# Taps before strip in each round of batch 0's warp

## The diff under test

In the loop over batch 0's four pairs of blocks, the taps of a pair are listed first and one strip of batch 1 behind them. All engines take their order from this list. The strips' numbers, buffers and semaphore counts stay.

```diff
             with eng.Fori(0, SB // 4) as it:
                 for i in range(2):
                     n = JB + 1 + i
+                    yield "taps", 0, it * 2 + i
                     yield "strip", 1, it * 2 + (i + 1), it * 2 + n, n % 2, it + n // 2
-                    yield "taps", 0, it * 2 + i
             yield "project", 0
```

## The program it belongs to

```python
# x: (2, 1024, 256) f32; per batch a shift and an angle
ix = ((yp / h * 2.0) + 1.0) * 0.5 * (w - 1)   # xp, yp: the rotated and shifted grid
iy = ((xp / w * 2.0) + 1.0) * 0.5 * (h - 1)
out = (gather(iy0, ix0) * (wy0 * wx0) + gather(iy0, ix1) * (wy0 * wx1)
       + gather(iy1, ix0) * (wy1 * wx0) + gather(iy1, ix1) * (wy1 * wx1))
# attention on the warped image
Q, K, V = out @ WQ + bQ, out @ WK + bK, out @ WV + bV
A = softmax(where(causal, Q @ K.T / sqrt(16), -1e5))
x = x + (A @ V) @ WO + 16 * bO
x = x + ffn(stencil(x))                       # 8 experts, top 2
```

## Where the time went without the edit

| what | value |
|---|---|
| median of 3 runs | 995.91 us (990.0 to 998.49) |
| profiled execution, its own time | 987.82 us |
| span of its trace | 985.7 us |
| busy: PE, DVE, ACT, POOL | 74%, 52%, 37%, 31% |
| DMA engines busy, 75 to 88 us | 0.95, 303 GB/s |
| 100 to 125 us | 0.85, 283 GB/s |
| 125 to 150 us | 0.92, 308 GB/s |
| 162 to 174 us | 0.74, 240 GB/s |
| 190 to 206 us | 0.72, 265 GB/s |
| granted TensorE clock, 100 to 150 us | 0.57 |

### One profiled run, no edit

How to read it: one execution, slowest core, us unless ns; L and a number is a source line. 1 busy time by engine, 2 the same in 40 slices (tenths; PEclk the granted TensorE clock), 3 DMA queues, 4 the chain that set the end, 5 groups by cost and what they waited for, 6 DMA issues and landing times.

```text
span 985.7 us, 13623 instructions
## 1 busy us (share of the span) xinstructions
PE 727.0 (74%) x4035; PEld 436.0 (44%) x4035; DVE 514.3 (52%) x1052; ACT 360.5 (37%) x912; POOL 309.7 (31%) x292
## 2 busy tenths in 40 slices
PE   0440121637687889888999958997779999999993
PEld 0440111223333433534445413774447777676662
DVE  6435555688566674758787741656323333333331
ACT  0213233361475735364654546121222222222221
POOL 1103444785688814000100051206211111122121
PEclk9865555776899999999999988998899999999998
DMA  7999798779835015989400032957679999899971
GB/s 231 302 247 331 262 315 273 274 242 295 235 112 190 23 50 180 331 270 343 170 31 15 2 118 84 339 163 244 178 246 303 305 292 292 289 370 314 293 199 17
DMA packets 136206, 216.13 MB, mean 219 GB/s; under 512 B 10357, under 2 KB 102058, under 8 KB 135978
## 3 DMA queue, kind: packets, MB, share of 16 engines
q1 hardware_dynamic: 114808, 150.78, 46.8%
q0 software_dynamic: 16784, 61.51, 20.3%
q10 hardware_dynamic: 4546, 3.08, 1.0%
HBM read 160.87 MB, written 56.37 MB: 220 GB/s over the span
## 4 chain that ended last, share of the span: by engine, by line
PE 53%; DVE 17%; DMA 11%; issue 6%; ACT 4%; another core or an unknown queue 4%; POOL 4%; SPq 1%; ACTq 0%; POOLq 0%; DVEq 0%
PE psum L1503 13%; PE psum L1487 13%; DVE arena L1734 6%; PE psum L1428 6%; PE psum L1257 5%; PE psum L1442 4%; DMA arena<-table,tap_col 4%; PE psum L1494 3%; DMA table<-arena 3%; DMA arena<-qk_rows 2%; ACT arena L1180 2%; PE psum L1391 1%; PE psum L1270 1%; DVE arena L1767 1%
## 5 line engine op out<-in xcount | busy, mean ns | idle before, releaser
L1180 ACT ACTIVATE arena<-psum 128x512 f32<-128x512 f32 (+3 forms) x384 | 170.9, 491 | 146.4 <-PE psum L1447 92.9
L1734 DVE TENSOR_REDUCE arena<-psum 128x2 f32<-128x1024 f32 (+2 forms) x192 | 176.2, 954 | 65.0 <-PE psum L1263 47.5
L1229 ACT ACTIVATE arena<-psum,b_cols 128x128 f32<-128x128 f32 x312 | 84.7, 382 | 267.1 <-PE psum L1494 245.3
L1503 PE MATMUL psum<-arena 128*128 128x256 f32 x624 | 142.9, 382 | 13.3 <-ACT arena L1229 13.3
L1487 PE MATMUL psum<-arena 128*128 128x512 f32 x312 | 141.4, 596 | 1.9 <-issue 1.8
L1257 PE MATMUL psum<-arena 96*128 96x512 bf16 (+3 forms) x384 | 107.5, 345 | 36.8 <-DMA arena<-qk_rows 18.1
L1442 PE MATMUL psum<-arena 99*128 99x512 bf16 (+3 forms) x384 | 114.8, 337 | 24.7 <-ACT arena L1180 18.3
L1503 PEld LDWEIGHTS psum<-arena 128*128 128x128 f32 x624 | 116.8, 192 | 29.4 <-issue 14.8
L2050 DVE COPY arena<-psum 128x1024 f32<-128x1024 f32 x39 | 47.8, 1225 | 93.7 <-PE psum L1487 93.1
L1428 PE MATMUL psum<-arena 128*32 128x512 f32 (+3 forms) x768 | 84.7, 514 | 0.5 <-ACT arena L1180 0.5
L1026 POOL DMA_INDIRECT results<-arena,home x23 | 36.4, 1581 | 153.2 <-DVE arena L2070 101.7
(11 more groups left out here) (215 smaller groups left out, 984.0 us busy)
## 6 DMA issues: line engine op xcount, KB each, us to landing
arena<-L_ffn_W SPq DMA_DIRECT2D x78, 1024.0 KB
pairs_x<-zeros SPq DMA_DIRECT2D x4, 4160.0 KB, 26.0
arena<-qk_rows SPq DMA_DIRECT2D x16, 768.0 KB, 8.1
table<-arena SPq DMA_DIRECT2D x20, 384.0 KB, 10.8
qk_rows<-arena SPq DMA_DIRECT2D x16, 384.0 KB, 5.1
arena<-pairs_x SPq DMA_DIRECT2D x39, 130.0 KB
qk_rows<-arena SPq DMA_DIRECT2D x16, 256.0 KB, 5.2
padded<-arena SPq DMA_DIRECT2D x2, 1328.0 KB
```

Source lines behind the costliest of these rows:

```text
L1180: nc.scalar.activation(probs[at % 2][h][:, q0:512], banks[turn % SCORE_BANKS][:, q0:512], ACT.Exp, scale=DH ** -0.5).then_inc(exp_done, 1)
L1229: ins = nc.scalar.activation(hidden_t[:, f], banks[3 + f // 4][:, (f % 4) * P:(f % 4 + 1) * P], ACT.Relu, bias=b1_cols[:, bass.ds(e, 1), f])
L1503: ins = t_.matmul(banks[5][:, 0:D], hidden_t[:, f], w2_slot[u][:, f], start=f == 0, stop=f == FC - 1)
L1734: return v.reduce_max(part[:, 2 * pair:2 * pair + 2, qb], psum[:, first:first + 2, 0:keys], AX_X)
```

## On the chip

New time over old: 1.0126, so slower.

The changed kernel takes 1009.36 us (median of 10, 998.95 to 1010.82) against 996.62 us before (989.33 to 1006.56): a ratio of 1.0126, 95% interval 1.0088 to 1.0163. The profiled execution's own time is 1009.26 us, its span 1007.1 us. The prediction was 1002 us, range 991 to 1014, with "within 1%" as the likeliest case. The time lies in the range, and the likeliest case is not the one that came: the measured 1.3% is more than 1%, though the interval reaches to 0.9%.

The account below looks back on a forecast made before the run. It took batch 0's rounds as bound by two table gathers, their hats and sums, with DMA engines 85 to 92% busy. A delay of about 8.5 us less 2 for the stack load gave +6 to +7: 1002 us, range 991 to 1014.

Parts of the forecast that it names:

- within 1%: Whole kernel: time within 1% of before, chance 0.56, against 0.07 for faster and 0.37 for slower by over 1%.
- the mechanism at the back: Behind the last taps: last strip exposed 5 us, store from near 182, 9 us to the gather, which starts near 191.
- the same shift: GpSimd's fourth late gather: gather 18 us late, 9.2 us of waiting ahead, so it follows the shift of about 8.5 us.
- the delay of the projection: Q/K projection: late hat near 194 to 195 stalls later chunks, stores, stack load and first scores by about 8.5 us.
- the worst case: Strongest way to end clearly slower: store takes 12 us, nothing saved in front, late gathers collide with Q/K stores, 1013 us.
- the saving in front: Ahead of batch 0's first taps: band and strip store leave, 4 us saved, taps end near 177 instead of 181.
- the stack load: Load behind the Q/K stores: with fewer late gathers beside it, gives 2 us back.
- the store's full 12 us: Last strip's store: in the slower case it takes 12 us to the waiting gather, where the estimate was 9.

Follow-up runs that it names:

- the front half of the change alone: Strips shifted in front but the last strip ahead of the last taps again, against the kernel before: 994.81 us against 998.58, ratio 0.999.

## Looking back

### Why the cost was twice what the prediction had, though inside its range

**The main cause.** The last strip of batch 1 now follows the last taps, so its store is done later, and with it the first late gather starts at 192.0 instead of 173.5 us. The late gathers move 4.7 MB. Before, they ran under the end of the taps and the start of the projection and were mostly over when the first Q/K store went out; now they run beside the stores of the first four projection chunks. ScalarE puts the eight chunks of Q and K into four buffers in turn, so it can read chunk 5 only when chunk 1's stores have landed. The first Q/K stores land 10.9 us after issue instead of 3.1 (medians of three), and chunk 5 waits 11.7 us for them instead of 3.8. The first attention score comes 12 us later, and the kernel takes 12.7 us more.

Three runs show it. The kernel before, with no strip moved and only that gather held back by 14 us, lost 9.1 us and had stores of 11.7 us. In it, in the changed kernel and in one with only the last strip moved, the eighth chunk came 26.6 to 27.3 us behind the first late gather, wherever the strip was. And the changed kernel with the gathers held until the first stack load was done, and the late hat moved behind the chunks, had stores of 3.1 us again and read its eighth chunk 21.4 us after the last copy of the taps, where it otherwise takes 38.3 (and before 25.2). With only the front of the order changed, the gather began 7.0 us later than before, and the stretch from the last copy to the first score stayed at 68.6 us (69.9 before): that much delay was free.

This agrees with the Trainium skill, "DMA: Bandwidth & Descriptors", section "Queues, rings and completion order": each DMA engine takes turns between the queue rows that have work, a packet at a time, so a store and a gather that are in flight together share the engines. The 3.1 against 10.9 us are this case's measure of sharing; that it goes by turns is not isolated by any run.

**Right: the mechanism at the back.** The prediction said that a strip, its store and behind it the late gather would be exposed. It put the gather near 191 us and ScalarE's late hat at 194 to 195; measured were 192.02 and 195.80. Inside, two terms missed and cancelled, which is luck: the store was issued at 185.1, not 182, because the last taps did not end sooner, and it needed 6.9 us to the gather that waits for it, not 9. It also said that GpSimd, with 9.2 us of waiting before the fourth late gather, would follow the same shift. That gather came 12.1 us later with 8.7 us of waiting left, as everything else. With only the last strip moved, the stretch from last copy to first score was 82.0 us, with the whole change 82.2, before 69.9.

**Mis-sized: the delay of the projection, forecast at 8.5 us, measured at 12.7.** I took the wait for the hat as what the later chunks carry on. It was right for the fourth chunk: 199.44 instead of 191.28, 8.2 us. But the fifth came 16.1 us later and the eighth 12.7. What the fifth chunk waited for was a store slowed by the gathers. The prediction moved these gathers into the stretch of the stores (0.8 MB a chunk) by its own reckoning, and had their collision only as a part of the worst case. With the hat moved out from between the chunks, the first six came sooner and the eighth didn't (219.4 against 218.9).

That the eighth chunk came 12.7 us later and not 16.1 has its own reason in the traces. Before, VectorE was busy for all of the 16 us from 190 to 206, slowed by GpSimd's multiplies beside it (the last section), and the store that chunk 8 waits for went out only when VectorE was done with chunk 4. After, VectorE was busy for 5.6 of these 16 us, and from chunk 5 to chunk 8 it took 6.2 us instead of 9.7.

**Mis-sized: the saving in front, forecast at 4 us, measured at 0.4.** The prediction took 2 MB of band and strip traffic at some 300 GB/s out of the stretch ahead of the first taps and counted over half of it. The first taps were issued 2.4 us sooner, but their first block's hats started only 0.4 us sooner (86.86 instead of 87.22) and the second pair 0.4 us sooner. (Over three traces with each order of the stages, the means are 2.0 us for the first taps and 0.6 us for the second pair.) In the trace the DMA engines' share from 72 to 97 us fell from 0.93 to 0.79: the room was there and the gathers didn't use it. Why not is left open; no run isolates it. With the front half of the change alone the kernel took 994.81 us against 998.58, a ratio of 0.999 with an interval from 0.9947 to 1.0034, in which both nothing and the 4 us have room.

**Mis-sized, small: the stack load, forecast to give 2 us back.** This is the load of the stored Q and K rows for attention. From its issue to VectorE's first maximum over scores it took 16.3 us instead of 17.1.

The sum, by first score: 12.7 for the projection, less 0.7 for the stack load, makes 12.0. The forecast's sum was 8.5 less 2, or 6 to 7. Of the 5.5 us between them, 4.2 are the projection's delay and 1.3 the stack load. The missing saving in front is not a term beside these: the forecast had it inside its 8.5 us, where the quicker store made up for most of it. The range held because its upper end had been set with that collision and with nothing saved in front, which both came; the store's full 12 us, the third part of that worst case, did not.

### What to carry to other kernels

When one item of a pipelined order goes from first to last, its work is the same and its deadline isn't: ask who waits for the last of its kind, and what that one's transfers will then run beside. A large gather that starts late can cost twice, once as a wait and once as traffic on small stores that used to have the engines nearly to themselves; idle DMA time given up (here 0.94 to 0.36 of the engines from 180 to 190 us) comes back as contention. A stall seen in a chain is worth only as much as the next wait behind it leaves: here the hat's stall of 6.3 us, moved out from between the first chunks, gained nothing at the chunk that mattered.

### What the runs showed that I had not expected

**The order of a load and a gather that meet.** From the issue of the first load of stored Q and K rows (the stack load) to VectorE's first maximum the traces show 16.2 to 17.1 us in the five kernels where the third late gather begins 1.4 us ahead of the load, and 9.4 to 9.9 us in the three where no late gather begins until 2.8 us or more behind it. The timelines of GpSimd, SyncE and VectorE before, then of the same kernel with the late hat moved behind chunk 4:

```profile
204.78 0.98 POOL L923 DMA_INDIRECT late_frac<-fracs,frac_index  x1 [0.90 <-POOL x L967]
...
206.20 0.86 SPq L613 DMA_DIRECT2D arena<-qk_rows  x2
...
223.25 0.78 DVE L1734 TENSOR_REDUCE arena<-psum 128x2 f32<-128x256 f32 x2 [5.93 <-PE psum L1263]
```
```profile
205.43 0.86 SPq L613 DMA_DIRECT2D arena<-qk_rows  x2
...
208.18 0.99 POOL L923 DMA_INDIRECT late_frac<-fracs,frac_index  x1 [0.90 <-ACT arena L1087]
...
215.35 0.78 DVE L1735 TENSOR_REDUCE arena<-psum 128x2 f32<-128x256 f32 x2 [2.21 <-PE psum L1264]
```

Those 7 us are about what moving the hat gained in the kernel before (0.75%). In the changed kernel with the hat moved they are there too: the load took 6.8 us less, and since the eighth chunk came 0.5 us later and 3.0 us were lost again behind the first maximum, the first score moved by 3.3 us. The load's place alone was not varied, so this is a reading of eight traces and not a test.

**VectorE's casts beside GpSimd's multiplies.** The timelines before, VectorE and GpSimd, and then VectorE after, where GpSimd is still issuing gathers:

```profile
189.49 4.05 POOL L957 TENSOR_TENSOR x<-x 128x768 f32<-128x768 f32 x2 [2.69 <-ACT x L1092]
...
189.83 2.05 DVE L1723 CAST arena<-arena 128x512 bf16<-128x512 f32 x1
```
```profile
198.62 0.42 DVE L1723 CAST arena<-arena 128x512 bf16<-128x512 f32 x1
```

The same cast takes 2.05 us and 0.42 us. The Trainium skill, "SBUF — State Buffer", section "SBUF: two separate sides", says that VectorE and GpSimd share one pair of ports under an exclusive lock that an instruction which needs the pair holds from its start to its end. The traces agree: the slow cast ended at 191.88, and the first of GpSimd's two multiplies (4.05 us together, from 189.49) ended near 191.5 by an estimate of half of that, 0.4 us earlier, which is what the cast takes alone. So the late gather's delay also took load off VectorE. Before, that load held back the chunks: VectorE was busy for 16.00 of the 16 us from 190 to 206. After, it was busy for 5.56, and the chunks waited for the stores instead.
